# Expert down product with activations stationary: a vision-transformer layer with a mixture of experts, fp32 by split halves

**Profiler page.** One profiled execution on the slowest core, in us unless ns is written; L12 is line 12 of the kernel. 1 busy time (PEld: TensorE's weight loads), 2 busy tenths in 40 slices (PEclk: granted clock), 3 DMA queues, 4 the chain that ended last, 5 costly groups with the idle time before them and its releaser, 6 DMA issues.

```text
span 425.1 us, 8961 instructions
## 1 busy us (share of the span) xinstructions
PE 385.9 (91%) x3628; PEld 308.0 (72%) x3628; DVE 265.3 (62%) x473; ACT 160.6 (38%) x278; POOL 218.1 (51%) x194
## 2 busy tenths in 40 slices
PE   5889979989949878959999999999999999999994
PEld 4778867767737566735888888888888888888872
DVE  0643547866848643752757668577577577586775
ACT  1214134437525331243535434443534344342330
POOL 2797237884543522212666655654664763763420
PEclk9999969999979968977999999999999999999998
DMA  7900130004000160000040030040030000000002
GB/s 246 364 8 0 29 128 3 5 3 153 2 2 3 32 267 0 2 0 0 1 151 0 2 148 0 2 148 0 0 119 29 0 1 2 1 0 2 0 0 99
DMA packets 5239, 20.72 MB, mean 49 GB/s; under 512 B 714, under 2 KB 2516, under 8 KB 4052
## 3 DMA queue, kind: packets, MB, share of 16 engines
q1 hardware_dynamic: 5204, 20.22, 12.9%
HBM read 19.17 MB, written 1.05 MB: 48 GB/s over the span
## 4 chain that ended last, share of the span: by engine, by line
PE 79%; DVE 9%; issue 3%; SPq 2%; DMA 2%; ACT 2%; POOL 1%; DVEq 0%; ACTq 0%
PE bank L417 17%; PE bank L419 16%; PE bank L418 16%; PE scores L417 5%; PE scores L418 5%; PE scores L419 5%; PE bank L523 3%; PE scores L584 2%; PE scores L598 2%; DMA raw<-in_x 2%; PE bank L613 1%; PE scores L575 1%; PE scores L478 1%; DVE yacc L978 1%; SPq L338 1%
## 5 line engine op out<-in xcount | busy, mean ns | idle before, releaser
L836 POOL TENSOR_TENSOR halves<-first,halves 128x512 fp32r<-128x512 f32 x63 | 87.6, 1393 | 63.0 <-ACT halves L688 57.4
L682 ACT ACTIVATE first<-first 128x512 f32<-128x512 f32 x64 | 40.5, 633 | 157.8 <-DVE first L987 157.8
L810 POOL TENSOR_TENSOR wlo<-raw,whi 128x512 fp32r<-128x512 f32 x48 | 67.4, 1406 | 45.1 <-ACT whi L675 44.5
L417 PE MATMUL bank<-xh,whi 128*128 128x512 f32 x156 | 64.9, 416 | 7.3 <-POOL wlo L810 5.3
L987 DVE TENSOR_SCALAR first<-bank,bias 128x512 f32<-128x512 f32 x39 | 29.2, 749 | 56.8 <-PE bank L419 56.8
L418 PE MATMUL bank<-xl,whi 128*128 128x512 f32 x156 | 63.7, 408 | 0.0
L419 PE MATMUL bank<-xh,wlo 128*128 128x512 f32 x156 | 63.5, 407 | 0.0
L417 PE MATMUL bank<-halves,whi 128*128 128x512 f32 x128 | 54.3, 424 | 1.2 <-DVE kr L965 1.2
L1002 DVE SCALAR_TENSOR_TENSOR first<-first 128x512 f32<-128x512 f32 x64 | 53.1, 829 | 0.0
L419 PE MATMUL bank<-halves,wlo 128*128 128x512 f32 x128 | 50.9, 398 | 0.0
L418 PE MATMUL bank<-halves,whi 128*128 128x512 f32 x128 | 50.8, 397 | 0.0
(11 more groups left out here) (158 smaller groups left out, 636.7 us busy)
## 6 DMA issues: line engine op xcount, KB each, us to landing
raw<-in_wffn SPq DMA_DIRECT2D x8, 1540.0 KB, 6.6
raw<-in_x SPq DMA_DIRECT2D x8, 384.0 KB, 6.8
raw<-in_wqkv SPq DMA_DIRECT2D x1, 1280.0 KB, 9.9
out<-h SPq DMA_DIRECT2D x8, 128.0 KB, 1.8
yacc<-in_wtok SPq DMA_DIRECT2D x2, 384.0 KB, 4.4
wo<-in_wo SPq DMA_DIRECT2D x1, 256.0 KB
sel<-in_sel SPq DMA_DIRECT2D x1, 256.0 KB
pos<-in_pos SPq DMA_DIRECT2D x1, 128.0 KB, 5.4
```

What stands on the lines that cost most here:

```text
L417: nc.tensor.matmul(dst, wh, xhi, start=first, stop=False)
L682: nc.scalar.activation(swish[:, p % 2], gate[:, p % 2], ACT.Silu, scale=ALPHA).then_inc(swish_done, 1)
L810: nc.gpsimd.tensor_tensor(wlo[slot][:, cols], source[:, cols], whi[slot][:, cols].bitcast(F32), ALU.subtract).then_inc(wlo_ready, 1)
L836: nc.gpsimd.tensor_tensor(al[:, p % 4], act[:, p % 2], ah[:, p % 4].bitcast(F32), ALU.subtract).then_inc(al_ready, 1)
```

**Timings so far.**

| what | value |
|---|---|
| time, median of 3 runs (lowest to highest) | 423.71 us (422.53 to 428.96) |
| the profiled execution, its own time | 426.95 us |
| its span (first to last instruction) | 425.1 us |
| busy: TensorE matmul / VectorE / ScalarE / GpSimd | 385.9 / 265.3 / 160.6 / 218.1 us |
| mean granted TensorE clock, share of full | 0.956 |
| chain that ended last: TensorE / VectorE / everything else | 79% / 9% / about 12% |

**Reference program.**

```python
h = tok(x)                                   # 1024 tokens, D = 256
h = h + attn(layernorm(h))                   # 16 heads, 16 tokens per image
x = layernorm(h)                             # N = 1024
logits = x @ router_weight.T + router_bias   # E = 8
topk_logits, topk_idx = top_k(logits, 4)
combine = zeros((N, E)).at[arange(N)[:, None], topk_idx].set(softmax(topk_logits))
gate, up = split(einsum('nd,ejd->nej', x, gate_up_proj) + gate_up_proj_bias, 2)   # 512 each
gate, up = minimum(gate, 7.0), clip(up, -7.0, 7.0)
act = (up + 1.0) * gate * sigmoid(1.702 * gate)
out = einsum('nei,edi->ned', act, down_proj) + down_proj_bias
return h + einsum('ned,ne->nd', out, combine)
```

**Change tried.** The down product is turned round: the split activations (128 inner features by 128 tokens) are stationary and 256 columns of weights stream past them, so that the output has tokens on partitions. A step has 12 down matmuls of 256 columns where it had 6 of 512. The routing weight is then one scalar per partition, and one VectorE instruction per tile of 128 tokens ("take") multiplies the product by it and adds it to the residual `h`, which is the output. The share matmuls, the split of the routing weights into three bf16 parts, the accumulator, the transposes at the end and their additions go away. The bias of the down product is made with tokens on partitions as well and added to `h`. In the first three units the down product runs tile by tile, after the unit's activations are complete, in two PSUM banks; from the fourth unit on it runs step by step in four. Each expert's weights arrive in six DMA transfers instead of one, each sent as soon as its place is free. All four orders are rewritten, part of the ranking of experts goes to GpSimd, the low half of one attention weight split goes from GpSimd to VectorE, and the loop over later experts is unrolled.

```diff
-WROW = WCOLS + 2 * IC
+BIASES = 2 * IC
+WROW = BIASES + WCOLS
...
-FIRST_STEPS = 16
-SINGLE = 14
+STEPS = EXPERTS * 2 * IC
+PREFIX = 16
+LAG = 3
+WHOLE = 3
...
+    order += [("scores", 4), ("x2T", 3), ("mix", 4), ("rT", 4), ("logits", 0), ("proj", 4), ("gu", 0)]
+    order += [("scores", 5), ("gu", 1), ("mix", 5), ("rT", 5), ("gu", 2), ("proj", 5), ("x2T", 4), ("lgT", 0)]
+    order += [("scores", 6), ("gu", 3), ("mix", 6), ("rT", 6), ("gu", 4), ("proj", 6), ("x2T", 5)]
+    order += [("scores", 7), ("dn", (0, 0)), ("mix", 7), ("rT", 7), ("dn", (0, 1)), ("proj", 7), ("x2T", 6)]
+    order += [("dn", (0, 2)), ("dn", (0, 3)), ("gu", 5), ("x2T", 7), ("gu", 6), ("logits", 1), ("gu", 7), ("cTf", 0)]
+    order += [("gu", 8), ("lgT", 1), ("gu", 9)] + unit("dn", 1) + [("gu", 10), ("downb", 0), ("gu", 11), ("downb", 1)]
+    order += [("gu", 12), ("cTf", 1), ("gu", 13)] + unit("dn", 2) + [("downb", 2), ("gu", 14), ("downb", 3)]
+    for p in range(15, STEPS):
         order += [("gu", p), ("dn", p - LAG)]
...
+    order += [("den", 5)] + step(1) + [("mix", 5), ("g", 2), ("proj", 5), ("m", 1), ("u", 2), ("x2T", 4), ("lgT", 0)]
+    order += [("norm2", 5), ("compare", 0)]
+    order += [("den", 6)] + step(3) + [("mix", 6), ("rank", 0), ("g", 4), ("proj", 6), ("m", 3), ("u", 4), ("x2T", 5)]
+    order += [("norm2", 6), ("den", 7), ("pick", 0), ("m", 4), ("mix", 7), ("take", (0, 0)), ("proj", 7), ("x2T", 6)]
+    order += [("take", (0, 1)), ("norm2", 7), ("take", (0, 2)), ("take", (0, 3)), ("g", 5), ("u", 5), ("m", 5)]
+    order += [("x2T", 7), ("g", 6), ("u", 6), ("g", 7), ("m", 6), ("u", 7)] + step(8) + [("lgT", 1), ("compare", 1)]
+    order += step(9) + [("rank", 1)] + unit("take", 1) + step(10) + [("downb", 0), ("pick", 1)] + step(11)
+    order += [("downb", 1)] + step(12) + step(13) + unit("take", 2) + step(14) + [("downb", 2)] + step(15)
+    order += [("downb", 3)]
+    for p in range(16, STEPS):
+        order += (unit("take", p // IC - 1) if p % IC == LAG else []) + step(p)
+    return order + [("m", STEPS - 1), ("al", STEPS - 1)] + unit("take", STEPS // IC - 1)
...
-        y_ps = [banks[2], banks[3]]
-        share_ps = scores[:, 3, :]
+        y_ps = [banks[2][:, 0:D], banks[3][:, 0:D], scores[:, 2, 0:D], scores[:, 3, 0:D]]
...
+        def buffer_of(p):
+            return 0 if p < PREFIX else p % 2
+
+        def y_of(u, i):
+
+            return y_ps[i % 2 if u < WHOLE else i]
+
+        def after_tile(u, i):
+            return u * TPH * IC + ((i + 1) * IC if u < WHOLE else TPH * (IC - 1) + i + 1)
+
+        def after_step(p):
+            return (p // IC + 1) * TPH * IC if p // IC < WHOLE else (p + 1) * TPH
...
+                for k in range(PIECES):
+                    cols = slice(BIASES + k * PIECE if k else 0, BIASES + (k + 1) * PIECE)
+                    if e == 0:
+
+                        arrived(sp, ("tok", min(NT - 1, 4 + (cols.stop - 1) // (FK * P))))
+                    elif e == 3:
+                        if k == 0:
+                            for c in range(DK):
+                                sp.wait_ge(wql_ready[c], 1)
+                            sp.wait_ge(scored, NT)
+                    else:
+                        sp.wait_ge(wlo_ready, held_before(e) * PIECES + k + 1)
+                    sp.dma_start(raw[raw_of(e)][:, cols], A_wffn[e][:, cols]).then_inc(raw_in[raw_of(e)][k], 16)
             for t in range(NT):
-                sp.wait_ge(out_ready, t + 1)
+                sp.wait_ge(y_added, (STEPS // IC - 2) * TPH + t + 1)
...
+            def weighted(u, i, m, p):
+                e, cols = unit_of(p)[0], slice(i * P, (i + 1) * P)
+                y = y_of(u, i)
+                high, low = (w[e % 2][:, GU + m * D:GU + (m + 1) * D] for w in (whi, wlo))
+                nc.tensor.matmul(y, ah[:, m, cols], high, start=m == 0, stop=False)
+                nc.tensor.matmul(y, ah[:, m, cols], low, start=False, stop=False)
+                return nc.tensor.matmul(y, al[:, m, cols], high, start=False, stop=m == IC - 1)
+
+            def room_for(u, i):
+                n = u * TPH + i
+                if u == WHOLE and i >= 2:
+                    pe.wait_ge(free[RING + i], total[RING + i])
+                    pe.wait_ge(y_ready, NT)
+                elif n < 2:
+                    pe.wait_ge(free[2 + i], through_ring[2 + i])
+                else:
+                    pe.wait_ge(y_added, n - 1 if u <= WHOLE else n - TPH + 1)
+
+            def down_tile(u, i):
+                split_weights(u * IC, PIECES)
+                pe.wait_ge(al_ready, (u + 1) * IC)
+                room_for(u, i)
+                for m in range(IC):
+                    last = weighted(u, i, m, u * IC)
+                last.then_inc(down_done, IC)
+
+            def down(p):
+                u, m = p // IC, p % IC
+                split_weights(p, PIECES)
+                if p == STEPS - 1:
                     pe.wait_ge(last_al_ready, 1)
                 else:
-                    pe.wait_ge(al_ready, it * PER + p + 1)
-                for c in range(DK):
-                    if begins(it, p, 1):
-                        pe.wait_ge(free[2 + c], through_ring[2 + c])
-                    elif m == 0:
-                        pe.wait_ge(y_taken, it * (PER // IC * DK) + (p // IC - 1) * DK + c + 1)
-                    col = GU + m * D + c * P
-                    last = split_product(y_ps[c][:], whi[e][:, col:col + P], wlo[e][:, col:col + P],
-                                         ah[:, s], al[:, s], m == 0, m == IC - 1)
-                last.then_inc(down_done, 1)
-
-            def share(dst, at, half):
-
-                expert = sel[:, bass.ds(at, 1)].rearrange("p e n -> p (e n)")
-                return nc.tensor.matmul(dst, expert, cT[:, half * HALF:(half + 1) * HALF], start=True, stop=True)
...
+                    pe.wait_ge(al_ready, p + 1)
+                for i in range(TPH):
+                    if m == 0:
+                        room_for(u, i)
+                    last = weighted(u, i, m, p)
+                    if m == IC - 1:
+                        last.then_inc(down_done, 1)
+                if m < IC - 1:
+                    last.then_inc(down_done, TPH)
...
-                    half, c = at
-                    taken(pe, ("cTf", half))
-                    nc.tensor.matmul(bank(job), bdown[:, c * P:(c + 1) * P], cTf[half], start=True, stop=True)\
-                        .then_inc(ready, 1)
-                elif kind == "share":
-                    taken(pe, ("cT", at // 2))
-                    if at == 0:
-                        pe.wait_ge(cz_ready, 1)
-                        pe.wait_ge(free[2 * RING - 1], total[2 * RING - 1])
-                        pe.wait_ge(y_ready, NT)
-                    else:
-                        pe.wait_ge(share_held, at)
-                    share(bank(job), at % 2, at // 2).then_inc(ready, 1)
+                    taken(pe, ("cTf", at // 2))
+                    for i in range(2):
+                        cols = slice((at % 2 * 2 + i) * P, (at % 2 * 2 + i + 1) * P)
+                        last = nc.tensor.matmul(bank(job)[:, i * D:(i + 1) * D], cTf[at // 2][:, cols], bdown[:],
+                                                start=True, stop=True)
+                    last.then_inc(ready, 1)
...
+                elif kind == "equal":
+                    pool.wait_ge(compared, at + 1)
+                    flat = equal.rearrange("p (t n) -> p t n", t=TPH)
+                    before = const[:, C_TRI:C_COLS].unsqueeze(1).broadcast_to([P, TPH, EXPERTS * EXPERTS])
+                    link(nc.gpsimd.tensor_tensor(flat, flat, before, ALU.mult))
+                    nc.gpsimd.tensor_tensor(above, above, equal, ALU.add).then_inc(ranked, 1)
...
-            def take_y(it, unit):
-
-                n = it * (PER // IC) + unit
-                dve.wait_ge(down_done, n * IC + IC)
-                dve.wait_ge(share_held, n + 1)
-                if not begins(it, unit, 1):
-                    dve.wait_ge(y_added, n * DK)
-                for c in range(DK):
-                    nc.vector.tensor_tensor(weighed[:, c], y_ps[c][:], share_sb[:, unit % 2], ALU.mult)\
-                        .then_inc(y_taken, 1)
-
-            def add_y(it, unit):
-
-                half = unit_of(unit * IC)[1]
-                n = it * (PER // IC) + unit
-                dve.wait_ge(y_taken, n * DK + DK)
-                if unit in (0, 2):
-                    for c in range(DK):
-                        taken(dve, ("downb", (half, c)))
-                for c in range(DK):
-                    src, dst = (early if unit < i else yacc_half[half] for i in (2, 1))
-                    nc.vector.tensor_tensor(dst[:, c], weighed[:, c], src[:, c], ALU.add).then_inc(y_added, 1)
-
...
+                elif kind == "compare":
+                    l, x, c, m, k = routed(at)
+                    taken(dve, ("lgT", at))
+                    link(nc.vector.tensor_reduce(m, l, AX, ALU.max))
```

(193 more changed lines are left out.)

393 lines of the change are left out of this document (104 added, 289 removed).

**Predicted.** The prediction took TensorE to bound the expert part, with only the count and pitch of matmuls mattering there. Its sum was 423.7 + 5 - 4 - 6 - 13 - 1 = 405 us, range 394 to 416.

**Outcome.** Change in run time: -2.7%.

The kernel after takes 413.25 us (median of 4 runs, 412.77 to 416.2), the kernel before beside it 423.97 us (422.53 to 428.96). The ratio is 0.973, with a 95% interval of 0.967 to 0.979. The time lies inside the predicted range, 8 us above the predicted value. The profiled execution of after took 412.77 us, that of before 426.95 us, so the two traces differ by 14.1 us of span where the medians differ by 10.7 us.

What follows compares the result with a forecast made beforehand.

Steps and rivals of the forecast that it cites:

- share matmuls: Expert part on TensorE: the 16 share matmuls go, at about 0.23 us each, about 4 us less.
- the transition: From 98 to 200 us: TensorE idle time and lost clock, half of 26 us counted as saved, 13 us less.
- the end: After the last down matmul: one take and the store remain of 8.1 us; 5 us less, plus 1 us for transposes.
- slack: In the transition: share products, ranking chain and shared-weight multiplication go or get several steps of slack; part of the 13 us.
- fewer small products: A separate term of the sum beside the transition's 13 us: 1 us less.
- the reference of the sum: Starting time of the whole kernel from which the terms were added and subtracted: 423.7 us.
- The price of the turned product: Down product: 768 matmuls x 0.12 us = 92 us replace 384 x 0.227 = 87 us, 5 us more.
- The rival, that the weight load is not hidden: Down product: each matmul takes the load's 0.19 us, 54 us more, about 459 us; chance of slower 0.03.
- The pieces of weights: Expert part, 200 to 412 us: TensorE bounds it, so whatever the weight transfers save there is worth nothing.

**Why the prediction was right on the side and the range, and 8 us too low.**

Four stretches are compared below, each cut at an operation of VectorE. Token tiles, of 128 tokens, count from 0 to 7; an expert step, one of 64, is a chunk of 128 inner features of one expert for half of the tokens. Attention's second half runs from the first operation on the output projection of token tile 3 to that of token tile 7, the last; the transition from there to the gate operation of expert step 16; the regular pattern from there to that of step 63; then comes the end.

**The main cause.** The old form needed each token's routing weight spread over all partitions: 16 share matmuls, the copies of their results, the split of the weights in three bf16 parts and its transposes. With this machinery alone left out of the old kernel (a constant in its place), the ratio was 0.973 (0.967 to 0.979), that of the whole change, and the transition took 59.6 us in its trace for 70.9 in that of the old kernel: 11.3 us less. The waits that it took away were 3.8 us on share copies and 0.6 us on weight parts. The rest is TensorE's busy time, 53.1 us for 60.0, with 8 matmuls fewer and a mean granted clock of 0.94 for 0.86. That the new form drops the machinery was read rightly from the profile.

**A second cause that the first had hidden.** The prediction also counted on slack: the ranking of the second half of the tokens would be needed some steps later. In the old kernel, moving that point later alone gave a ratio of 1.000 (0.995 to 1.004); TensorE then waited for VectorE's gate operation (2.3 us) and still for the share copies (3.8 us). With the machinery out as well the ratio was 0.959 (0.954 to 0.964) against 0.973 without the later place. So the slack is worth something only when the share copies no longer stand in the same stretch.

**The two together, and a coincidence.** The old kernel with both of these edits took 56.0 us in the transition, 14.9 us less than without them. The new kernel took 59.6 us there, but with one expert step more in it (4.2 us of matmuls); without that step it is 55.4 us. As a whole the new kernel is about 6 us slower than the old one with both edits (0.973 for 0.959), although its end is 5.4 us shorter: it pays for the turned product and for a slower second half of attention, both below. That its ratio is that of the old kernel with the machinery alone left out is therefore a coincidence.

**The term that was mis-sized: the transition, 13 us of 26.** The estimate took TensorE's idle time (13 us) and the half clock (about 13 us) of the old kernel from 123 to 200 us and counted half of the 26 us as saved, and 1 us more for fewer small products. The half was chosen and not worked out, so that the time fell inside the range is in part luck. The 13 us of half clock were also taken over all 77 us, idle time included; over the 64 us in which TensorE was busy the same working gives 11 us. In the transition 11.3 us went, or 15.5 us if the expert step that moved into it is taken off. What the prediction left out stands just ahead: the new order of attention's second half and the first expert steps took 59.85 us, with one expert step less in it, for 57.19, so 6.8 us more for nearly the same work (0.7 us of it is a part of attention's v product that now comes after the cut). From projection 3 to step 16 the traces thus differ by 8.7 us, where 14 us was counted. Of the 8 us that the prediction was too low, this term is 5.4 us, the reference of the sum (below) 3.4 us, the regular pattern and the end 1 us; the first half of the kernel, of which the prediction said nothing, gave back 1.5 us.

In attention's second half idle time rose from 10.0 to 13.2 us and the clock fell from 0.94 to 0.83. In the new order no expert work stands between the copy of a turned token tile and the scores that need its bank, and the down product, which must wait for a whole unit, can't fill the gap. The longest wait of the old kernel there, on GpSimd's split of weights, is gone, and four others of over 2 us came (old kernel first, then new; engine and line, releaser, us in total, times, longest):

```profile
PE bank L417 <- POOL wlo L810: 5.3, 1, 5.3
```

```profile
PE scores L545 <- issue: 3.8, 1, 3.8
PE scores L545 <- DVE lg L869: 3.5, 1, 3.5
PE bank L412 <- issue: 3.0, 1, 3.0
PE scores L545 <- POOL kr L742: 2.4, 1, 2.4
PE scores L568 <- ACT e_sb L664: 0.5, 1, 0.5
```

That the order makes a part of two of these waits (the first two) was shown: with the copies placed first on VectorE they were 1.65 us shorter each. That they cost the 6.8 us was not shown, since that kernel was not faster (ratio 0.981, 0.975 to 0.988, beside 0.973). How much of the 6.8 us is waiting and how much the half clock that goes with it stays open. The size itself is uncertain by some 4 us: the stretch took 56.7 to 61.0 us in the five traces with the old order there, and 59.1 to 62.4 us, with a step less, in the three traces of the new kernel and its variants.

**The reference of the sum.** The rows came from an execution of 426.95 us, 3 us above the median that the sum started from. The traces differ by 14.1 us, the medians by 10.7 us; some of the stall and half clock that was counted on as saved was probably that execution's own. Its mean granted clock was 0.956; later runs of the same kernel took 421.8 us at 0.968 and 428.0 us at 0.957.

**The price of the turned product: nearly right, 6.4 us for 5.** Predicted were 768 matmuls x 0.12 us for 384 x 0.227 us, 5 us more. Regular steps take 195.04 / 47 = 4.150 us in the old kernel, 191.76 / 47 = 4.080 us in the old kernel with the machinery left out, and 196.46 / 47 = 4.180 us in the new one. So the turned form costs 0.10 us a step, which would be 6.4 us in 64 steps, and the machinery had cost 0.07 us a step, which would be 4.5 us (predicted for the share matmuls: 4 us). In the regular pattern the change is 1.4 us slower.

**The rival, that the weight load is not hidden: did not come about.** With 128 columns of weights to load for 256 columns streamed, each matmul would have taken 0.19 us. They start 0.12 us apart, as in attention's v product, from which the estimate was taken.

**The end: right.** Predicted were 6 us less; from the gate operation of step 63 on it was 5.4 us. The last multiply-and-adds and a store stand behind the last matmul, 3.7 us for 8.1.

**The pieces of weights: rightly left out of the sum.** With one transfer for each expert in the new kernel the transition took 59.58 us for 59.56, and the ratio to the old kernel was 0.979 (0.972 to 0.986) beside 0.973 (0.967 to 0.979).

**What to carry to other kernels.**

Turning a product round so that a per-token factor becomes a scalar per partition costs a little in the matmuls (0.10 us in a step of 4.1 us here) and is worth what the spreading of that factor costs, here mostly in the stretch where TensorE still waits and runs below full clock (11.3 us, beside 3.3 us in 47 regular steps). One stall can hide another in the same stretch: moving the ranking's place showed nothing while the share copies stood, and 6 us without them, so test such edits together as well as alone. When an order is rewritten, cost the stretch that lends the slack as well as the one that gains it.

**What the runs showed of the hardware that was not expected.**

A matmul of 256 columns costs more than half of one of 512, but only at the full clock. Matmuls of the new kernel in one timeline: 512 columns at the upper level of the clock (2.4 GHz), then 512 and 256 at the lower (1.2 GHz), then 256 at the upper:

```profile
107.47 0.39 PE L413 MATMUL bank<-xl,whi 128*128 128x512 f32 x1
107.70 0.39 PE L414 MATMUL bank<-xh,wlo 128*128 128x512 f32 x1
...
117.82 0.63 PE L413 MATMUL bank<-xl,whi 128*128 128x512 f32 x1
118.25 0.63 PE L414 MATMUL bank<-xh,wlo 128*128 128x512 f32 x1
...
138.33 0.41 PE L446 MATMUL bank<-whi,halves 128*128 128x256 f32 x1
138.54 0.41 PE L447 MATMUL bank<-wlo,halves 128*128 128x256 f32 x1
...
141.94 0.28 PE L448 MATMUL bank<-whi,halves 128*128 128x256 f32 x1
142.06 0.28 PE L446 MATMUL bank<-whi,halves 128*128 128x256 f32 x1
```

At the lower level the starts are 0.43 us apart for 512 columns and 0.21 us for 256. At the upper they are 0.227 (933 of them in 212 us in the old kernel) and 0.120, so that two of 256 cost 0.013 us more than one of 512: 384 such pairs are the 5 us of the sum. The Trainium skill, "TensorE: Matmul & The Clock Gate", section "Wait — 56ns, not 53.3ns?", gives the columns divided by 1.2 GHz at the lower level and the columns divided by 2.4 GHz plus about 2.5 ns at the upper. The trace agrees at the lower level. At the upper, 256 columns take 0.120 us, where an estimate by that rule is 0.109; in the rule's form the fixed part is about 13 ns here, at 512 columns as at 256, and the measurement decides. Each of these fp32r matmuls has a weight load of its own; whether the type or the load makes the larger fixed part, no run here shows.
